# Two normalisations moved from VectorE to ScalarE in two passes, and another spread of the row maxima

### What is the reference?

```
def _layernorm(x, axis=-1, eps=1e-05):
    m = jnp.mean(x, axis=axis, keepdims=True)
    v = jnp.var(x, axis=axis, keepdims=True)
    return (x - m) / jnp.sqrt(v + eps)
...
    x = L0_attn_x                       # (4, 1024, 128)
    xn = _layernorm(x, axis=-1)
    x = x + _L0_attn_ref(xn, ...) + _L0_ffn_ref(xn, ...)      # linear attention; spiking feed-forward
    xn = _layernorm(x, axis=-1)
    x = x + _L1_attn_ref(xn, ...) + _L1_ffn_ref(xn, ...)      # causal softmax attention; fp4 feed-forward
```

### Which lines change?

The first normalisation of a batch (`norm1`, line 1603) and the second (the loop at line 1679) leave VectorE. ScalarE does each in two passes over the eight tiles: one subtracts the mean (Identity with a bias, which needs the mean only), one multiplies by the root in place (Copy with a scale, which needs the root). The moments give the negative mean. On VectorE the moments of the next batch come ahead of the spikes of the second half; on GpSimd the root of the next batch comes ahead of the low parts of the first half. The shares of the row maxima change; by them the maxima in the twelve steps of a group go from 10, 4, 0, 3, 4, 1, 2, 1, 2, 3, 2, 0 to 10, 5, 0, 1, 4, 2, 2, 1, 2, 3, 2, 0, and one maximum moves by a step in each of the lists used at the start.

```diff
...
@@ -384,7 +388,7 @@
 
 
         UNITS = [(tb, j) for tb in range(TT) for j in range(HG)]
-        SHARE = [13, 9, 2, 6, 14, 4, 6, 2, 8, 14, 8, 2]
+        SHARE = [16, 10, 0, 4, 13, 7, 6, 7, 7, 14, 8, 2]
         EARLY = len(UNITS)
         units_of, u, spent = [], 0, 0
         total = sum(tb + 2 for tb, _ in UNITS[:EARLY])
@@ -399,9 +403,9 @@
 
         OWN = CT * HG
         LEAD = 8
-        own_of = [range(OWN + sum([4, 6, 2, 4][:k]), OWN + sum([4, 6, 2, 4][:k + 1])) for k in range(CT)]
+        own_of = [range(OWN + sum([4, 6, 3, 3][:k]), OWN + sum([4, 6, 3, 3][:k + 1])) for k in range(CT)]
         first_of, u, spent = [range(0)] * CT, LEAD, 0
-        FSHARE = [12, 5, 7, 4, 10, 11, 9, 5]
+        FSHARE = [12, 5, 6, 4, 11, 11, 9, 5]
         total = sum(tb + 2 for tb, _ in UNITS[LEAD:])
         for k in range(NS - CT):
             n0 = u
@@ -1044,6 +1048,23 @@
                 act.wait_ge(num_ready, 1 + NCH * a)
                 av(qT0[:, c * W:(c + 1) * W], PC[:, :], ACT.Copy).then_inc(qT0_ready, 1)
 
+            def centre_xa(b):
+
+                act.wait_ge(var2_ready, b + 1)
+                act.wait_ge(xa_turned, 1 + NCH * b)
+                for i in range(TT):
+                    last = av(xa[:, i, :], x_all[:, b * TT + i, :], ACT.Identity, bias=less2[:, i:i + 1])
+                last.then_inc(xa_centred, 1)
+
+            def scale_xa(b):
+
+                act.wait_ge(xa_centred, b + 1)
+                act.wait_ge(rr_ready, b + 1)
+                for c in range(NCH):
+                    for i in range(c * CT, (c + 1) * CT):
+                        last = av(xa[:, i, :], xa[:, i, :], ACT.Copy, scale=rr[:, i:i + 1])
+                    last.then_inc(xa_ready, 1)
+
             def take_xa(b, c):
                 act.wait_ge(xa_turned, 1 + NCH * b + c + 1)
                 act.wait_ge(v1_ready, 1 + NCH * b)
@@ -1064,7 +1085,23 @@
                 av(parts[:, c, 0, 0, :], qkr[:, c, 0, :], ACT.Copy)
                 av(parts[:, c, 1, 2, :], qkr[:, c, 1, :], ACT.Copy).then_inc(hi_ready, 1)
 
+            def norm1(a):
+
+                act.wait_ge(var1_ready, a + 1)
+                act.wait_ge(xn_turned, 1 + NCH * a)
+                for i in range(TT):
+                    last = av(xn[:, i, :], x_all[:, a * TT + i, :], ACT.Identity, bias=mean1[:, i:i + 1])
+                last.then_inc(x_centred, 1)
+                act.wait_ge(x_centred, a + 1)
+                act.wait_ge(rs1_ready, a + 1)
+                for c in range(NCH):
+                    for i in range(c * CT, (c + 1) * CT):
+                        last = av(xn[:, i, :], xn[:, i, :], ACT.Copy, scale=rs1[:, i:i + 1])
+                    last.then_inc(xn_ready, 1)
+
             def act_batch(a, b, after):
+                if b is None:
+                    norm1(a)
                 if a is not None:
                     take_xn(a, 0)
                 if b is not None:
@@ -1083,12 +1120,17 @@
                     square_qk(a, 0)
                     take_y(a, 0)
                     take_q(a, 0)
+                    if b is not None:
+                        centre_xa(b)
                     for f in range(FB):
                         relu_square(a, 1, f)
                         if f == 1:
                             take_v0(a, 1, 0)
                     take_v0(a, 1, 1)
                 if b is not None:
+                    if a is None:
+                        centre_xa(b)
+                    scale_xa(b)
                     take_xa(b, 0)
                 if a is not None:
                     square_qk(a, 1)
@@ -1104,10 +1146,13 @@
                         take_m(0, 0)
                         take_xq(0)
                     high_parts(b, 0)
+                    if after is not None:
+                        norm1(after)
                     take_v1(b, 1)
                     high_parts(b, 1)
                 else:
                     setup_fp4()
+                    norm1(after)
 
 
             def take_m(n, c):
@@ -1324,10 +1369,10 @@
                     end_x(0)
                     split_m(0, 0)
                     norm_x(1)
-                if b is not None:
-                    low_parts(b, 0)
                 if after is not None:
                     root1(after)
+                if b is not None:
+                    low_parts(b, 0)
                 if b is not None and a is not None:
                     low_parts(b, 1)
 
@@ -1520,7 +1565,7 @@
             def tile_of(b, i):
                 return x_all[:, bass.ds(b * TT + i, 1), :].rearrange("p o c -> p (o c)")
 
-            def moments(b, mean, var, ve, ready):
+            def moments(b, mean, var, ve, ready, sign=0.5, less=None):
 
                 v.memset(d2[:, 0:1], 0.0)
                 for i in range(TT):
@@ -1529,7 +1574,9 @@
                 v.tensor_tensor(d2[:, :], st[:, :, 1], st[:, :, 4], ALU.subtract)
                 v.tensor_tensor(ms[:, :], st[:, :, 1], st[:, :, 4], ALU.add)
                 link(v.tensor_tensor(ve[:, :], st[:, :, 2], st[:, :, 5], ALU.add))
-                v.tensor_scalar(mean, ms[:, :], 0.5, None, ALU.mult)
+                v.tensor_scalar(mean, ms[:, :], sign, None, ALU.mult)
+                if less is not None:
+                    v.tensor_scalar(less, ms[:, :], -0.5, None, ALU.mult)
                 v.tensor_tensor(d2[:, :], d2[:, :], d2[:, :], ALU.mult)
                 link(v.tensor_scalar(ve[:, :], ve[:, :], 1.0 / C, None, ALU.mult))
                 link(v.scalar_tensor_tensor(var[:, :], d2[:, :], 0.25, ve[:, :], ALU.mult, ALU.add))
@@ -1598,16 +1645,7 @@
             def moments1(a):
 
                 dve.wait_ge(x_in, 16 * (a + 1))
-                moments(a, mean1[:, :], var1, ve1, var1_ready)
-
-            def norm1(a):
-                dve.wait_ge(rs1_ready, a + 1)
-                dve.wait_ge(xn_turned, 1 + NCH * a)
-                for c in range(NCH):
-                    for i in range(c * CT, (c + 1) * CT):
-                        last = v.tensor_scalar(xn[:, i, :], tile_of(a, i), mean1[:, i:i + 1], rs1[:, i:i + 1],
-                                               ALU.subtract, ALU.mult)
-                    last.then_inc(xn_ready, 1)
+                moments(a, mean1[:, :], var1, ve1, var1_ready, -0.5)
 
             def add_attention(b, c):
                 dve.wait_ge(proj_ready, 1 + NCH * b + c + 1)
@@ -1632,7 +1670,6 @@
                                         ALU.mult).then_inc(ao_ready, 1)
                 if b is None:
                     moments1(a)
-                    norm1(a)
                 if a is not None:
                     relu_qk(a, 0, 0)
                 if b is not None:
@@ -1650,7 +1687,8 @@
                 if b is not None:
 
                     dve.wait_ge(x1_ready, 1 + NCH * (b + 1))
-                    moments(b, mean2[:, bass.ds(b * TT, TT)], var2, ve2, var2_ready)
+                    moments(b, mean2[:, bass.ds(b * TT, TT)], var2, ve2, var2_ready,
+                            less=less2[:, :])
                 if a is None:
                     for u in range(4):
                         fp4_x(0, u)
@@ -1674,13 +1712,8 @@
                     relu_qk(a, 1, 1)
                 if b is not None:
                     dve.wait_ge(r3_ready, b + 1)
-                    link(v.tensor_tensor(rr[:, :], rs2[:, bass.ds(b * TT, TT)], r3[:, :], ALU.mult))
-                    dve.wait_ge(xa_turned, 1 + NCH * b)
-                    for c in range(NCH):
-                        for i in range(c * CT, (c + 1) * CT):
-                            last = v.tensor_scalar(xa[:, i, :], tile_of(b, i), mean2[:, bass.ds(b * TT + i, 1)],
-                                                   rr[:, i:i + 1], ALU.subtract, ALU.mult)
-                        last.then_inc(xa_ready, 1)
+                    v.tensor_tensor(rr[:, :], rs2[:, bass.ds(b * TT, TT)], r3[:, :],
+                                    ALU.mult).then_inc(rr_ready, 1)
                 if a is not None:
                     norm_qk(a, 1)
                 if a is None:
@@ -1693,9 +1726,9 @@
                     setup_scaled()
                 if a is not None:
                     norm_k2(a, 1)
+                    if after is not None:
+                        moments1(after)
                     spikes(a, 1)
-                if after is not None:
-                    moments1(after)
                 if a is not None:
 
                     dve.wait_ge(kv_ready, 1 + NCH * (a + 1))
@@ -1705,8 +1738,6 @@
                     v.tensor_scalar(kvx[:, C:C + H], hsel[:, :], ksum[:, 0:1], None, ALU.mult).then_inc(kvx_ready, 1)
                 if b is not None:
                     rotate(b, 1)
-                if after is not None:
-                    norm1(after)
                 assert ch.n == ((SETUP_LINKS + N_LINKS) * (b is None) + N_LINKS * (after is not None) +
                                 VA_LINKS * (a is not None) + VB_LINKS * (b is not None)), ch.n
 
```

(10 more changed lines are left out.)

### Where does the old version spend its time?

The page is one execution under the profiler, slowest core; times in us unless marked ns, Lnnn a source line. Parts: engine busy times, 40 slices in busy tenths (PEclk is TensorE's granted clock), DMA queues, the critical chain, the costliest instruction groups (busy, mean ns, idle before and its releaser), DMA issues.

```text
span 899.3 us, 14594 instructions
## 1 busy us (share of the span) xinstructions
PE 770.4 (86%) x4843; PEld 390.2 (43%) x4843; DVE 719.7 (80%) x1732; ACT 503.0 (56%) x1012; POOL 467.8 (52%) x690
## 2 busy tenths in 40 slices
PE   2567858769776779999999999999999999999997
PEld 1346547446453323434444444444344444444354
DVE  5794896995857768898898898988988988989733
ACT  0332423414310435767777777677677777776773
POOL 5312355374273834566556466565665564665532
PEclk9898989969886869999999999999999999999999
DMA  6100013211020142120220220211202202200011
GB/s 198 47 1 1 0 36 77 30 36 36 1 70 1 36 109 32 16 36 2 38 37 2 36 36 4 37 20 19 38 2 37 38 2 36 34 5 2 2 36 59
DMA packets 27081, 28.84 MB, mean 32 GB/s; under 512 B 3072, under 2 KB 20352, under 8 KB 26752
## 3 DMA queue, kind: packets, MB, share of 16 engines
q1 hardware_dynamic: 27008, 27.92, 15.3%
HBM read 18.08 MB, written 8.39 MB: 29 GB/s over the span
## 4 chain that ended last, share of the span: by engine, by line
PE 54%; DVE 32%; ACT 7%; issue 6%; POOL 1%; DMA 0%; ACTq 0%; DVEq 0%; POOLq 0%
PE PC L833 13%; DVE PA L1719 11%; PE PB L808 11%; PE PA L797 10%; ACT area L1207 6%; PE PD L857 3%; PE PD L876 3%; PE PA L670 3%; PE PA L662 3%; DVE area L1608 2%; DVE area L1574 2%; PE PA L624 1%; DVE area L1527 1%; PE PB L644 1%; PE PD L817 1%
## 5 line engine op out<-in xcount | busy, mean ns | idle before, releaser
L1719 DVE CUSTOM_DVE_ANT_0 PA<-PA,strip 128x640 f32<-128x640 f32 (+3 forms) x496 | 368.3, 790 | 71.4 <-PE PA L797 71.0
L1207 ACT ACTIVATE area<-PB 128x512 f32<-128x512 f32 (+1 forms) x512 | 287.5, 588 | 139.8 <-PE PB L808 137.0
L808 PE MATMUL PB<-area 99*128 99x512 bf16 (+3 forms) x768 | 219.6, 333 | 15.1 <-ACT area L1207 2.9
L797 PE MATMUL PA<-area 96*128 96x512 bf16 (+1 forms) x752 | 193.2, 334 | 16.7 <-DVE area L1719 11.3
L833 PE MATMUL PC<-area 128*32 128x512 f32 (+2 forms) x1152 | 128.5, 550 | 0.0
L1412 POOL TENSOR_SCALAR_AFFINE_SELECT area<-area 128x256 f32<-128x256 f32 x160 | 67.6, 427 | 116.8 <-ACT area L1207 115.2
L808 PEld LDWEIGHTS PB<-area 99*128 99x128 bf16 x768 | 64.6, 97 | 146.4 <-ACT area L1207 63.3
L797 PEld LDWEIGHTS PA<-area 96*128 96x128 bf16 x752 | 64.5, 99 | 101.3 <-DVE area L1719 70.9
L1412 POOL TENSOR_SCALAR_AFFINE_SELECT cossin<-cossin 128x512 f32<-128x512 f32 (+1 forms) x64 | 40.5, 633 | 86.1 <-ACT cossin L1207 86.1
L598 PE MATMUL PC<-ident,area 128*128 128x128 f32 x128 | 22.8, 307 | 61.8 <-DVE area L1608 37.6
L1719 DVE DVE_READ_ACCUMULATOR2_ANT area<- 128x1 f32 x512 | 71.8, 140 | 0.1
(11 more groups left out here) (159 smaller groups left out, 1300.3 us busy)
## 6 DMA issues: line engine op xcount, KB each, us to landing
qparts<-area SPq DMA_DIRECT2D x24, 128.0 KB, 2.4
kparts<-area SPq DMA_DIRECT2D x24, 128.0 KB, 2.4
area<-qparts SPq DMA_DIRECT2D x16, 192.0 KB
area<-kparts SPq DMA_DIRECT2D x16, 192.0 KB
x_all<-in SPq DMA_DIRECT2D x4, 512.0 KB, 4.1
area<-qparts SPq DMA_DIRECT2D x16, 128.0 KB
area<-kparts SPq DMA_DIRECT2D x16, 128.0 KB
out<-area SPq DMA_DIRECT2D x8, 256.0 KB, 2.3
```

The source lines that it names most:

```text
L797: last = mm(max_rows(n, u)[:, s0:s0 + sw], qst[par][0:KA, j, tb * P:(tb + 1) * P], kst[par][0:KA, j, s0:s0 + sw], start=True, stop=True)
L808: last = mm(PB[:, (BEFORE[k] + p) % 2, h * w:(h + 1) * w], kst[par][0:KM, HP[k] * p + h, s * P:(s + 1) * P], qst[par][0:KM, HP[k] * p + h, ...
L1207: av(probs[k % SLOTS][:, hp * p:hp * (p + 1), off:W], PB[:, (BEFORE[k] + p) % 2, 0:hp * w].rearrange("p (h t) -> p h t", h=hp), ACT.Exp).t ...
L1719: v.tensor_tensor_reduce(scores, scores, strip[:, T - w:T], 1.0, -3.4e38, ALU.add, ALU.max, mx[:, tb // CT, tb % CT, j:j + 1]).then_inc(ma ...
```

### How long did it take before?

| | |
|---|---|
| time, median of 3 runs | 899.96 us (898.51 to 903.14) |
| profiled execution: its time, its span | 901.05 us, 899.3 us |
| TensorE (PE) busy | 770.4 us, 86% |
| VectorE (DVE) busy | 719.7 us, 80% |
| ScalarE (ACT) busy | 503.0 us, 56% |
| GpSimd (POOL) busy | 467.8 us, 52% |
| chain that ended last | PE 54%, DVE 32%, ACT 7%, issue 6%, POOL 1% |

### Did it help?

Change in run time: -2.7%.

The changed kernel takes 876.28 us (873.54 to 876.88, 4 runs) where the kernel before took 899.88 us (898.51 to 903.14, 4 runs): 23.6 us less, a ratio of 0.9727 (95% interval 0.9694 to 0.9760). The profiled execution took 873.54 us, its span is 871.7 us.

A forecast was written before the change was run, and what follows sets the result against it. The prediction took VectorE to bound the first part, up to about 300 us, and TensorE the second. Its terms, -4.5 - 2.5 - 10 + 3 + 2 = -12 us, gave 888 us, 8 times in 10 between 880 and 897.

The forecast's parts named there:

- the new spread of the maxima: Second part's row maxima, redistributed over a group's steps: together with the last batch, forecast to change the time by about 0.
- one row: Second part: matmuls for the maxima wait for VectorE only 3.6 us in 400 us, with TensorE setting the end.
- the strongest way to another end: Second part: one more maximum in a wrong step costs TensorE 1.2 us in each of 15 groups, +18 us, 906 us.
- Both normalisations together: All batches: savings on VectorE less what is given back, forecast sum -12 us.
- First normalisation: First part: moving it to ScalarE saves at the opening and in later batches, less GpSimd's interference, 15 us in all.
- the opening: First four tiles of the first normalisation: about 1.0 us on ScalarE replaces 5.50 us on VectorE, -4.5 us.
- the second batch: First part: with moments ahead of the spikes, the 1.66 us root runs beside other work, -2.5 us.
- the third and fourth: First part, third and fourth batch: VectorE's chain loses 5.01 us of normalisation each, -10 us.
- interference between GpSimd and VectorE: First part: GpSimd's splitting runs beside the spikes instead of the moments, 1 us each in two batches, +2 us.
- Second normalisation: First part: ScalarE, at other work, ends its scaling about 1 us later in each of three batches, +3 us.

### Why the prediction missed

It forecast 888 us, between 880 and 897; the kernel takes 876.28 us. It had the right sign, and twice the forecast gain came.

**The step that failed, and the largest single cause of the gain: the new spread of the maxima.** The prediction put it down as about 0. With the new lists alone the kernel took 886.08 us against 901.87 us, a ratio of 0.9845 (0.9786 to 0.9904); with the normalisations alone 889.79 us (0.9883, 0.9814 to 0.9953). The spread shortens each steady group of the second part from 35.33 to 34.41 us, 12.0 us in thirteen of these periods (a period runs from one group's down projection, a matmul of the feed-forward, to the next). Three profiles with the new list of the groups have 34.41 us and three with the old one 35.33 us, each with moved and with unmoved normalisations, so the period does not hang on these. The spread moves three of 32 maxima a group by one or two steps. One of them alone, moved a step later out of a step in which VectorE was behind, gave 34.88 us: ahead of the down projection TensorE no longer waited for PSUM that VectorE had not yet emptied (3.13 us instead of 3.91 us for the stretch). The other two alone gave 34.73 us and left that stretch at 3.89 us; by which wait they save their 0.6 us was not shown.

**Why this was overlooked.** The prediction took one row, matmuls of the maxima waiting 3.6 us for VectorE in 400 us, for all that VectorE's pace could cost TensorE. In thirteen groups TensorE was idle 14.8 us in all, most of it not in that row, and the weight loads of the maxima waited 50.9 us for VectorE. The new spread took 5.6 us from the idle time and 6.5 us from the busy time, for the same 3069 matmuls at a granted clock of 1.00. Those 6.5 us are, as far as the rows tell, waiting that the modelled ends of the matmuls count as work: a matmul of 512 columns is drawn 0.38 us long, while back to back the next one starts 0.22 us after it, so up to 0.16 us of waiting behind each shows as busy. This is an argument from the rows, not a measurement; the new lists also change the place of three maxima in TensorE's own order, and the waits of weight loads for ScalarE fell too (49.6 to 39.1 us). The Trainium skill's page "Perfetto Trace Analysis", section "Identifying the Most-Contended Engine", says that TensorE's busy share is no good measure of how near it is to its limit. The trace agrees: a TensorE that was 97% busy in the steady groups (444.56 of 459.33 us) still gave back 2.6% of their time. The prediction did name the spread as the strongest way to another end, but only for the worse: one wrong step times 15 groups, 18 us. The number of groups was nearly right (the list rules 14 of the sixteen); that the sign could be the other way was left out.

**Both normalisations together: the forecast sum came, in part by luck.** The forecast for them was 12 us, and with the old lists they gave 12.1 us (901.87 to 889.79). But by these times the first gave 19.9 us in place of 15 and the second took 7.9 us in place of 3, and the kernel before alone scatters over 894.87 to 904.72 us. In the profiles the two gain 7.6 us up to the numerators of the last batch (253.73 to 246.12 us; these are matmuls of its linear attention and mark a place in the first part), and 4.2 us more in the start of the second part, where no term of the sum lay and which varies by as much without the change (below).

**First normalisation: the total right, its parts not.** The forecast was 4.5 us at the opening, 2.5 in the second batch and 10 in the third and fourth, less 2 for interference between GpSimd and VectorE: 15 us. With this normalisation alone moved, the numerators of the last batch start 15.2 us earlier (253.73 to 238.52 us; the four other profiles with the old normalisations have 250.39 to 256.10 us there), and the kernel, its lists of maxima still the old ones, takes 881.93 us (0.9794, 0.9735 to 0.9852). Up to the numerators of batch 0 it gained 3.7 us, where the opening and the second batch should give 7.0; in the three rounds behind it gained 4.9, 4.3 and 2.3 us, 11.5 us in place of 10 less 2, and the interference fell where it was forecast to grow. That the total fits is luck in part.

The opening gave 3.5 us in the changed kernel, since a pass takes 2.44 us and not 1.6. Tiles read from SBUF with a bias or a scale of their own take 0.30 us each; the row used for the size was a copy out of PSUM, at 0.2 us. The Trainium skill, "ScalarE: Activation LUTs", section "What ACT_TABLE_LOAD costs", gives an activation with one operand of 128x1 about 280 ns + 0.833 ns an element, less some 93 ns back to back; for 128 elements an estimate by that page is 294 ns. The trace agrees with 2.44 us for eight, 305 ns each.

**Second normalisation: right in sign, mis-sized.** The forecast was 3 us given back in three batches. It costs 7.9 us: 889.79 us with both moved, 881.93 us with the first alone. In the second round the way from the turn of the queries to the turn of the normalised tiles is 12.71 instead of 10.78 us. Of these 1.93 us, 1.27 are what the prediction meant: ScalarE scales behind its list of relus. The 0.66 it left out are the centring of 2.43 us, which stands in the same list ahead of a relu that TensorE waits for. From numerators to numerators the three batches grow by 2.0, 3.2 and 3.9 us (the run with the first alone had entered the second round 1.5 us later). At this place TensorE stands idle 3.16 instead of 1.89 us; in the third round the four turns after it took 1.09 us instead of 0.63, with the granted clock at the lower of its two levels (0.50, 1.2 GHz) instead of the upper. How much of the larger two the clock explains was not measured by itself.

**The rest: the start of the second part.** Between the last queries and the first down projection the profiled runs of the kernels before and after differ by 5.3 us (79.52 and 74.24 us). Over eight profiles this stretch goes with its granted clock: 79.52 us at 0.83 (kernel before), 77.81 at 0.85 (list of the groups alone), 75.82, 75.32 and 74.24 at 0.89 (first normalisation alone, both alone, the whole change), 74.88, 74.59 and 73.79 at 0.93 (two maxima moved, one moved, all lists alone). The two kernels with one and two maxima moved have the normalisations of the kernel before and its lists for the opening, and yet took 4.9 and 4.6 us less than it. So the 5.3 us can't be put down to the change; the clock was not varied by itself, so that it is the cause stays an observation.

### What carries over to other kernels?

Where a cycle repeats many times and its busiest engine is 97% busy, look at when the buffers it fills come free, not only at its own named waits: one of 32 items moved a step later was worth 0.45 us a group here, and the number of groups made the spread about half of the gain. Taking work from the engine on the chain pays where the new engine has been idle long before the result is wanted (15 us for the first normalisation), and costs where it stands in the list of an engine that others wait for (8 us for the second). Size a moved operation by a row with the same source and the same kind of operands.

### What did the runs show that was not expected?

Which work stands beside which decides what GpSimd costs VectorE. Before, the moments of the next batch ran beside GpSimd's splitting; after, the spikes do. The moments' last steps and the spikes' sums in the second round, first before, then after:

```profile
124.80 1.13 DVE L1531 TENSOR_TENSOR area<-area 128x8 f32<-128x8 f32 x1
...
120.25 0.69 DVE L1575 SCALAR_TENSOR_TENSOR area<-area 128x512 f32<-128x512 f32 x1
```

```profile
115.74 0.17 DVE L1576 TENSOR_TENSOR area<-area 128x8 f32<-128x8 f32 x1
...
120.20 1.54 DVE L1622 SCALAR_TENSOR_TENSOR area<-area 128x512 f32<-128x512 f32 x1
```

An operation on 8 elements a partition went from 1.13 to 0.17 us, one on 512 from 0.69 to 1.54 us. The moments as a whole fell from 6.17 us (122.55 to 128.72) to 2.78 us (113.89 to 116.67); the last five operations of the spikes grew from 4.37 to 6.21 us (2.15, 0.69 and 1.53 us before, 3.14, 1.54 and 1.53 after). So the interference fell by about 1.5 us in this round (2.3 us in the next, by the same rows), where the prediction had added 1 us. The wait is about as long for 8 elements as for 512 (0.96 and 0.85 us), and the operation on 8 elements that began at 124.80 us ended at 125.93 us, as GpSimd's did (123.61 to 125.90 us). The Trainium skill, "SBUF — State Buffer", section "SBUF: two separate sides", says that a VectorE operation with two inputs in SBUF and a GpSimd operation that reads SBUF exclude each other for a whole instruction. The trace agrees in these rows.

At the opening the move took away a scatter, too. In two of the five profiles with the old first normalisation the first turn of the normalised tiles came at 20.6 us and not at 17.0: there one of VectorE's tiles took 7.03 us, while GpSimd was filling memory for 7.04 us, where in the others no tile took more than 3.54 us. In the three profiles with the first normalisation on ScalarE the turn came at 13.49 to 13.57 us.
